# GpSimd computes the norms of the second chunk, and four projections move one chunk later

### Which function is being tuned?

```python
xn = layernorm(x)                                  # x: 1 x 2048 x 256
q = (xn @ Wq + bq)   # 16 heads of 16;  k, v = (xn @ Wk + bk), (xn @ Wv + bv)   # 4 groups of 16
q_hat = q / (norm(q, axis=-1) + 1e-6)
k_hat = k / (norm(k, axis=-1) + 1e-6)
q_r = rope(q_hat * alpha * sqrt(16));  k_r = rope(k_hat)
attn = softmax(causal(q_r @ k_r.T / sqrt(16)))     # one group of k, v serves 4 heads
x + (attn @ v) @ Wo + bo + ffn(xn)                 # ffn: ternary weights, silu(gate) * up, rms norm, projection
```

### Which lines change?

For the second chunk the sums of squares over each head, their root, and the sum with 1e-6 move from DVE to POOL, which makes them after its first values copy and before its first mask; DVE takes the reciprocal and goes on. The sum of 16 squares is a tree of four adds instead of one reduction. The projections of blocks 12 to 15 move from steps 11, 13, 15 and 17 of the second chunk to steps 1, 3, 5 and 9 of the third, and POOL's copy of their values goes with them.

```diff
-Q_STEP = {11: 12, 13: 13, 15: 14, 17: 15}
+Q_STEP = {1: 12, 3: 13, 5: 14, 9: 15}
...
-        if c == 1 and n - first[c] in Q_STEP:
+        if c == 2 and n - first[c] in Q_STEP:
...
+            def scale_1():
+
+                pool.wait_ge(squared, 2 * BPC)
+                for k in range(2):
+                    sq_k = squares_1[k][:, :, 0:QK].rearrange("p n (h d) -> p n h d", d=D)
+                    half = [t[:, 2 * QKH * k:2 * QKH * (k + 1)].rearrange("p (n h) -> p n h", n=2) for t in (psq, py)]
+                    add = nc.gpsimd.tensor_tensor
+                    for w, (src, dst) in ((8, (sq_k, sq_k)), (4, (sq_k, sq_k)), (2, (sq_k, sq_k))):
+                        link(add(dst[:, :, :, 0:w], src[:, :, :, 0:w], src[:, :, :, w:2 * w], ALU.add))
+                    link(add(half[0], sq_k[:, :, :, 0], sq_k[:, :, :, 1], ALU.add))
+                link(nc.gpsimd.tensor_scalar(py[:, :], psq[:, :], 1e-30, None, ALU.max))
+                root = proot[:, :]
+                link(nc.gpsimd.tensor_scalar(root.bitcast(i32), py[:, :].bitcast(i32), -0.5, float(0x5f3759df), ALU.mult, ALU.add))
+                link(nc.gpsimd.tensor_scalar(py[:, :], py[:, :], -0.5, None, ALU.mult))
+                for _ in range(3):
+                    link(nc.gpsimd.tensor_tensor(pa[:, :], root, root, ALU.mult))
+                    link(nc.gpsimd.tensor_tensor(pb_[:, :], pa[:, :], py[:, :], ALU.mult))
+                    link(nc.gpsimd.tensor_scalar(pa[:, :], pb_[:, :], 1.5, None, ALU.add))
+                    link(nc.gpsimd.tensor_tensor(root, pa[:, :], root, ALU.mult))
+                link(nc.gpsimd.tensor_tensor(pa[:, :], psq[:, :], root, ALU.mult))
+                nc.gpsimd.tensor_scalar(pscale[:, :], pa[:, :], 1e-6, None, ALU.add).then_inc(pscale_ready, 1)
+
+            scale_1()
             pool.wait_ge(xh_ready, PAIRS)
...
-                if kind == "c" and c == 1 and i == RATIO - 1:
+                if kind == "c" and c == 2 and i == 0:
                     values(NCH - 1)
...
-                elif c == 1:
-                    dve.wait_ge(squared, 2 * BPC)
-                    for k in range(2):
-                        ins = nc.vector.tensor_reduce(
-                            n2[:, 2 * QKH * k:2 * QKH * (k + 1)].rearrange("p (n h) -> p n h", n=2),
-                            squares_1[k][:, :, 0:QK].rearrange("p n (h d) -> p n h d", d=D), AX.X, ALU.add)
-                    link(ins)
...
+                if c == 1:
+                    dve.wait_ge(pscale_ready, 1)
+                    link(nc.vector.reciprocal(n2[:, :], pscale[:, :]))
+                else:
...
...
                     if e[1] == 0:
-                        squares(1)
                         rope_a(1)
                         rope_b(1)
```

More of the change, by code:

```diff
@@ L175, in layer_kernel @@
         nvy = sb("nvy", [128, BPC * QKH], f32)
+        psq, pscale = sb("psq", [128, BPC * QKH], f32), sb("pscale", [128, BPC * QKH], f32)
+        pa, pb_, py, proot = [sb(f"pn{k}", [128, BPC * QKH], f32) for k in range(4)]
         rstd = sb("rstd", [128, NBLK], f32)
@@ L249, in layer_kernel @@
         big_ready = sem("big_ready")
+        pscale_ready = sem("pscale_ready")
         shift_ready = sem("shift_ready")
@@ L692, in rope_a @@
                 rows = qkv_v[:, BPC * c:BPC * (c + 1), 0:QK]
[L693 to L699, removed]
+                if c == 1:
+                    dve.wait_ge(pscale_ready, 1)
+                    link(nc.vector.reciprocal(n2[:, :], pscale[:, :]))
+                else:
+                    link(nc.vector.tensor_scalar(nvy[:, :], n2[:, :], 1e-30, None, ALU.max))
+                    root = rb[:, 0:NH]
+                    rsqrt(root, nvy[:, :], nva[:, :], nvb[:, :])
+                    link(nc.vector.tensor_tensor(nva[:, :], n2[:, :], root, ALU.mult))
+                    link(nc.vector.tensor_scalar(nvb[:, :], nva[:, :], 1e-6, None, ALU.add))
+                    link(nc.vector.reciprocal(n2[:, :], nvb[:, :]))
                 n2n = n2[:, :].rearrange("p (n h) -> p n h", n=BPC)
```

### What did one profiled run look like?

The page is one execution under the profiler, slowest core; times in us unless marked ns, Lnnn a source line. Parts: engine busy times, 40 slices in busy tenths (PEclk is TensorE's granted clock), DMA queues, the critical chain, the costliest instruction groups (busy, mean ns, idle before and its releaser), DMA issues.

```text
span 432.4 us, 7579 instructions
## 1 busy us (share of the span) xinstructions
PE 385.5 (89%) x2916; PEld 155.1 (36%) x2916; DVE 283.5 (66%) x584; ACT 333.6 (77%) x422; POOL 139.1 (32%) x195
## 2 busy tenths in 40 slices
PE   4778868799998999998979989999999899999994
PEld 4455314124432142212222321211223466666664
DVE  4869895997526409997154399997412766666665
ACT  1277866796797979998979999999999555656560
POOL 5640375065045040303020050200202344545452
PEclk9889988699999999999999999999999999999998
DMA  6600002000100000111000002120000000101011
GB/s 164 171 0 2 3 27 74 3 0 2 49 26 4 27 2 0 50 51 43 7 9 21 24 26 73 50 73 2 26 2 0 26 0 2 49 2 51 0 49 50
DMA packets 15563, 13.37 MB, mean 31 GB/s; under 512 B 6048, under 2 KB 12960, under 8 KB 15520
## 3 DMA queue, kind: packets, MB, share of 16 engines
q1 hardware_dynamic: 14944, 12.59, 9.4%
q10 hardware_dynamic: 576, 0.21, 0.2%
HBM read 6.50 MB, written 2.10 MB: 20 GB/s over the span
## 4 chain that ended last, share of the span: by engine, by line
PE 40%; ACT 26%; DVE 18%; issue 12%; POOL 2%; DMA 1%; POOLq 0%; DVEq 0%; ACTq 0%
ACT probs L589 25%; PE pp L1181 12%; PE pp L1134 9%; PE pp L1113 5%; PE pp L1197 5%; PE pp L1069 3%; DVE yden L792 2%; PE pp L988 2%; POOL probs L487 2%; DVE rb L349 1%; DVE ra L354 1%; DMA x<-in_L_attn_x_dram 1%; DVE ra L359 1%; PE pp L1037 1%; DVE ra L704 1%
## 5 line engine op out<-in xcount | busy, mean ns | idle before, releaser
L589 ACT ACTIVATE probs<-pp 128x1024 f32<-128x1024 f32 x272 | 253.1, 1123 | 25.5 <-PE pp L1113 25.1
L1134 PE MATMUL pp<-probs,vst 128*32 128x512 f32 (+3 forms) x1280 | 150.1, 551 | 10.0 <-POOL probs L487 5.6
L487 POOL TENSOR_SCALAR_AFFINE_SELECT probs<-probs 128x256 f32<-128x256 f32 (+1 forms) x112 | 55.5, 514 | 232.9 <-ACT probs L589 230.2
L1113 PE MATMUL pp<-stacks 64*128 64x512 f16 (+3 forms) x640 | 97.9, 357 | 16.7 <-ACT probs L589 5.0
L1113 PEld LDWEIGHTS pp<-stacks 64*128 64x128 f16 x640 | 24.8, 94 | 133.4 <-ACT probs L589 102.4
L515 POOL TENSOR_TENSOR probs<-probs 128x512 f32<-128x512 f32 x28 | 42.7, 1526 | 35.7 <-ACT probs L610 35.5
L1181 PE MATMUL pp<-xh,qkv 128*128 128x512 f16 x128 | 48.5, 379 | 1.4 <-DVE probs L956 1.4
L1181 PE MATMUL pp<-xl,qkv 128*128 128x512 f16 x128 | 48.5, 379 | 0.0
L1134 PEld LDWEIGHTS pp<-probs,vst 128*32 128x32 f32 x1280 | 27.4, 109 | 58.7 <-issue 41.7
L601 ACT ACTIVATE probs<-pp 128x512 f32<-128x512 f32 x32 | 19.1, 597 | 30.7 <-PE pp L1181 30.5
L956 DVE TENSOR_TENSOR probs<-probs,pp 128x512 f32<-128x512 f32 x32 | 21.9, 685 | 20.3 <-ACT probs L601 17.4
(11 more groups left out here) (142 smaller groups left out, 387.7 us busy)
## 6 DMA issues: line engine op xcount, KB each, us to landing
x<-in_L_attn_x_dram SPq DMA_DIRECT2D x4, 512.0 KB, 5.6
w<-in_L_ffn_w_gate_up_dram SPq DMA_DIRECT2D x8, 256.0 KB, 2.9
ynum<-yraw SPq DMA_DIRECT2D x16, 128.0 KB, 2.7
yden<-yraw SPq DMA_DIRECT2D x16, 128.0 KB, 2.8
out_dram<-x SPq DMA_DIRECT2D x3, 512.0 KB, 2.9
w<-in_L_ffn_w_proj_dram SPq DMA_DIRECT2D x4, 256.0 KB, 2.9
out_dram<-x SPq DMA_DIRECT2D x4, 128.0 KB, 1.8
wqkv<-in_L_attn_Wq_dram SPq DMA_DIRECT2D x1, 256.0 KB, 6.3
```

Source lines behind the costliest of these rows:

```text
L487: nc.gpsimd.affine_select(out=d, in_=d, compare_op=ALU.is_ge, fill=0.0, base=0, pattern=[[0, d.shape[1]], [1, BLK]], channel_multiplier=-1 ...
L589: nc.scalar.activation(probs_v[:, n % PRING, 2 * p:2 * p + 2, :], pair(SLOT[("S", n, p)])[:, :, :], ACT.Exp, scale=exp_scale).then_inc(pro ...
L1113: ins = mm(pair(SLOT[u])[:, j, col:col + CH - q0], kst[rows, i, BLK * s:BLK * (s + 1)], qst[rows, c % 2, RATIO // 2 * i + p, q0:CH], start ...
L1134: ins = mm(acc(i)[32 * r:32 * r + 32, q0:CH], vst[:, s, i, :], probs_v[:, n % PRING, bank, col:col + CH - q0], start=s == 0, stop=n == LAS ...
```

### What were the times without the change?

| what | value |
|---|---|
| time, median of 3 runs | 436.39 us (433.05 to 437.4) |
| the profiled execution's own time, and its span | 434.27 us, 432.4 us |
| mean granted TensorE clock | 0.973 |
| busy: PE, ACT, DVE, POOL | 385.5, 333.6, 283.5, 139.1 us |
| 46 to 61.8 us (most of the first chunk): PE, ACT, DVE, POOL busy of 15.8 | 11.29, 14.77, 15.08, 10.84 |
| 61.8 to 75 us: PE, ACT busy of 13.2; granted clock | 11.93, 6.82; 0.76 |
| 95 to 110 us (in the second chunk): PE, ACT busy of 15 | 14.64, 11.32 |
| 110 to 130 us (in the second chunk): PE, ACT busy of 20 | 19.41, 16.73 |
| 130 to 150 us (end of the second, start of the third): PE, ACT busy of 20 | 17.65, 17.53 |

### What was predicted before the run?

DVE was taken to set the first chunk, with PE idle 2.98 us for its copy. From 436.4 us: minus 2.5 (norms), plus 1 (first scores), minus 1 (clock), minus 0.5 (projections, net) gives 433.4 us, range 429.5 to 438.5.

### Did it help?

The kernel now needs 1.2% more time.

The changed kernel took 440.63 us (median of 4 runs, 438.65 to 442.16) against 434.92 us of before (4 runs, 433.05 to 437.4). The ratio is 1.0124, with a 95% interval of 1.0083 to 1.0165: it is slower, by 3.6 to 7.2 us.

What follows compares the result with a forecast made beforehand.

Steps and rivals of the forecast that it cites:

- The projections leave a stretch where PE is nearly full and ACT is not, saving 7.6 us at most, say 6.5.: Second chunk: taking four projections of 1.9 us PE time each away saves 7.6 us at most, 6.5 us assumed.
- The projections enter a stretch with little slack on PE, near 1.5 us each, 6 us.: Third chunk, where ACT ran 14 exps without a gap: four projections cost near 1.5 us each, 6 us.
- DVE is freed of the norms 2.5 us before its old reciprocal.: First chunk: POOL makes the norms in 12.5 us from 36.3, so DVE's reciprocal starts at 48.8 instead of 51.35 us.
- POOL beside the first rope delays the first scores by 1 us.: First chunk: POOL working beside DVE's rope, which the first scores wait for, costs 1 us of delay.
- A shorter wait may give back 1 us of clock.: PE after its 2.98 us wait for the accumulators' copy: it ran at the lower clock; a shorter wait returns 1 us.
- the norms' part of the forecast: First chunk: 2.5 us gained by the earlier reciprocal, 1 us lost on first scores, 1 us won back in PE's clock.
- POOL and DVE hold each other up, 439.5 us: Norms come after 51.35 us, first scores and masks 2 to 3 us late; slower by over 1% had chance 0.13.

### Why was the prediction wrong?

The main cause of the slowdown is the move of the projections. In the traces it costs 4.4 us in the third chunk, where ACT had been running without a gap and PE then sets the pace, and wins nothing in the second, where PE then stands still for DVE. Moved alone, with all norms on DVE, the projections made the kernel slower by a ratio of 1.0163 (1.0093 to 1.0234); with the norms alone on POOL it was 0.9995 (0.9967 to 1.0023); the whole change measured 1.0124 (1.0083 to 1.0165).

The prediction was 433.4 us, in a range of 429.5 to 438.5; measured were 440.63. It started from 436.4 us, where the kernel before has 434.92 with one run more: a gain of 3.0 us was forecast, and 5.7 were lost. Its steps:

- *The projections leave a stretch where PE is nearly full and ACT is not, saving 7.6 us at most, say 6.5.* This is the step that failed, and with it the forecast. The second chunk did not get 6.5 us shorter but 2.0 us longer (60.57 against 58.54 us). PE was 14.64 of 15 us busy there, but its work was bounded by DVE too: scores wait for a PSUM pair that DVE frees only behind the rope of the third chunk. In the kernel before they started at 106.39 us, with 0.24 us of waiting; without the projections ahead of them, at 106.35, with 5.56 us of waiting (before, then after):

```profile
106.39 0.61 PE L1113 MATMUL pp<-stacks 64*128 64x512 f16 x4 [0.24 <-DVE x L898]
```

```profile
106.35 0.60 PE L1137 MATMUL pp<-stacks 64*128 64x512 f16 x2 [5.56 <-DVE x L922]
```

  The first two projections had filled a time in which PE could do nothing else, and a busy share cannot show that: the small wait for DVE in the trace of before could. The other two stood behind this point, 3.1 us of PE from start to start, and were lost there as well: 1.2 us to PE's lower clock after the long wait and 1.5 us to a second wait for DVE, so that the rest of the chunk took 26.44 us in place of 26.67. The 7.6 us were too high a bound besides: from start to start the four projections delayed PE by 6.5 us.
- *What this step left out: an engine that gets its work earlier meets others at another moment.* POOL's subtraction for the feed-forward part (xl) starts when the masks of a pass are done. In the changed kernel that is at 101.28 us in place of 105.30; 2.3 us of this come from the chunk's earlier start and the rest from the projection that has left. It now falls in the middle of DVE's rope, whose last four additions then take 4.06 us in place of 2.20. With xl taken out of the way of the changed kernel the ratio fell from 1.0124 to 1.0013; with the projections at their old place the same edit moved it only from 0.9995 to 0.998. With the output projections of the first chunk put later as well, so that their additions do not queue behind the rope, the ratio was 0.9966, and the second chunk 6.1 us shorter than before. So the second chunk can get shorter, once nothing on DVE holds PE. But the projections left in place, with only the subtraction later, took 433.92 us, against 433.25 for this kernel, with overlapping intervals: that moving them pays is not shown, and the same two edits without the move were not run.
- *The projections enter a stretch with little slack on PE, near 1.5 us each, 6 us.* Right in kind; the third chunk is 4.4 us longer in the trace, 1.1 each, and in three pairs of traces that differ by the move alone 3.8 to 5.2 us longer.
- *DVE is freed of the norms 2.5 us before its old reciprocal.* Too high: 0.46 us in the change's trace, of which nothing was left at the accumulator's copy (61.78 us, before 61.80). POOL's chain took 14.48 us in place of the 12.5 estimated. The excess is in the tree of adds, 6.9 us with its gaps, from 36.37 to 43.25, against 4.6 by the estimate; whether the strided reads or DVE's own operations stretched it was not separated.
- *POOL beside the first rope delays the first scores by 1 us.* Too low: it was 2.02 us in the change's trace (47.97 against 45.95), where DVE's addition of 1280 elements took 2.20 us in place of 1.49, and 2.95 to 5.09 us in the five other traces with the norms on POOL. PE waited for DVE ahead of its transposes for 3.29 to 5.62 us in these six, before 1.42, and in the five it then made transposes at half clock.
- *A shorter wait may give back 1 us of clock.* Undersized in the change's trace, and the only gain there was: 2.30 us at the start of the second chunk. PE waited 0.62 us in place of 2.98, because it came later and not because the copy came earlier, and went on at 2.4 GHz (8 matmuls in 1.06 us) where it had gone on at 1.2 (1.93 us). It does not come every time: the six traces with the norms on POOL start the second chunk at 72.22 to 74.99 us, the two with the norms on DVE at 74.52 and 75.08. In the timed runs of the norms alone no gain can be told from zero. So the norms' part of the forecast, 2.5 us net, did not come about either.
- *POOL and DVE hold each other up, 439.5 us* was the way to the other side. It came near the time by luck. They did hold each other up, and with the norms alone on POOL the first scores came 2.95 us late (48.90), but that kernel took 434.67 us against 434.45 before; the costly places were the second and the third chunk, by way of the projections.

DVE's small operations show the holding up best. This is the changed kernel, at 88 us:

```profile
88.36 2.07 DVE L658 SCALAR_TENSOR_TENSOR rb<-nvb,rb 128x80 f32<-128x80 f32 x1
90.47 2.29 DVE L722 TENSOR_TENSOR nva<-n,rb 128x80 f32<-128x80 f32 x1
```

```profile
88.20 2.13 POOL L526 TENSOR_TENSOR xl<-xT,xh 128x1024 f16<-128x1024 f32 x1
90.30 2.36 POOL L531 TENSOR_TENSOR x<-x,bo 128x1024 f32<-128x1024 f32 x1
```

Operations that take 0.24 us elsewhere end 0.1 us after the operation of POOL beside which they began. The Trainium skill states the rule for this (SBUF — State Buffer, "Who interferes with whom"): DVE and GpSimd share one pair of ports, "it's an exclusive lock", and a DVE instruction with two SBUF inputs contends with a GpSimd instruction that reads SBUF; this trace agrees, 2.07 us for 0.24. The Trainium skill also has DVE structurally about 2x faster at elementwise work (GPSIMD Engine Reference, "Key points"); here the norms took 5.95 us on DVE and 14.48 on POOL, 2.4 times as long, beside DVE's work and with a tree in place of a reduction.

### What carries over to other kernels?

Before work is moved out of a stretch where an engine is full, find the next thing which that engine waits for there and when it comes: here a wait of 0.24 us showed that scores could come hardly any earlier, and of the four projections taken away neither the two ahead of that point nor the two behind it won more than 0.3 us. Ask as well what each engine will start earlier, and whether that falls on the critical operations of an engine with which it collides. A move from one full stretch to another has two prices, and both have to be read from what ends the waits in each. And one trace is one execution: the gain of 2.30 us that the change's trace shows at the start of the second chunk is missing in two of six.

### What did the runs show of the hardware that was not expected?

How large the blocking is between POOL and DVE: one subtraction of 1024 elements by POOL makes a DVE operation of 80 elements take 2.07 us in place of 0.24, and four additions of the rope 4.06 in place of 2.20. A DVE operation with a single input is held up too: in the kernel before, one with a scalar over 80 elements took 2.25 us in place of 0.20 beside POOL's addition of 1024 elements to x. POOL's own small operations do the same: with its tree of adds beside it, a DVE addition of 1280 elements took 2.20 us in place of 1.49, and 1.49 to 2.18 in the other five traces with that tree.

What a wait costs through the clock: after waits of 2.98 us (the kernel before) and 5.56 us (the change) the next eight or sixteen value matmuls took 1.93 us, in place of 1.06 or 1.07; after 0.62 us they did not slow down. The length of the wait does not settle it. PE waited 3.29 us for DVE ahead of its first transposes both in the change and in the kernel with the first chunk's output projections later; the next 24 transposes took 1.50 and 1.58 us, but the last 16 took 1.06 us in the one and 1.91 in the other (the change first):

```profile
42.89 1.50 PE L1061 MATMUL pp<-identh,qs 128*128 128x128 f16 x24 [3.29 <-DVE qs L750]
...
45.17 1.06 PE L1057 MATMUL pp<-identh,qs 128*128 128x128 f16 x16
```

```profile
43.02 1.58 PE L1061 MATMUL pp<-identh,qs 128*128 128x128 f16 x24 [3.29 <-DVE qs L750]
...
45.68 1.91 PE L1057 MATMUL pp<-identh,qs 128*128 128x128 f16 x16
```

From the start of these transposes to the first scores it is 5.08 us in the one and 6.31 in the other, and why the clock fell in one and not in the other is open.
